# A two-layer graph kernel: node arrays in rotating buffers, a lagged residual, fewer slots and an unrolled loop

### What does this kernel compute?

```python
def l0(h, W, U, w_scale):                 # W = adj
    K = 0.5 * (W + W.T) * sigmoid(U @ U.T)
    d = rsqrt(max(K.sum(-1), 1e-12))
    return w_scale * (K * d[:, None] * d[None, :]) @ h

def l1(h, adj, W, a):
    h = h @ W
    lh = leaky_relu(h, 0.2)
    e = (lh @ a[:64])[:, None] + (lh @ a[64:])[None, :]
    dj = 0.8 * adj + 0.2 * e
    att = softmax(where(dj > 0, dj, -1e12), axis=0)      # over the first node index
    return relu(att @ h)

x = x + l0(relu(layernorm(x)), adj, U, w_scale)
x = x + l1(relu(layernorm(x)), adj, W, a)
```

### What does the change do?

The node array of a graph sits in one of three rotating buffers (`nodes`) from its load to its store, and both residuals are added in place by VectorE: that of layer 0 in 16 instructions that also give the row sums, that of layer 1 one step later, at j = 1. The sum over lone nodes is 32 small matrix multiplications of `hidden` with `flag`, and enters as the bias of the copy of `acc1`. The transposed rows have two slots (`LEFTS = 2`), so on TensorE the multiplication of row r - 2 stands ahead of the transposes of row r. The degree sum of row r - 1 is an activation on ScalarE, placed behind the copies of row r; VectorE only clamps, the second row of a j later than before. Tiles are kept in the order in which the transposes back deliver them (`AT`), so the copies that reordered them are gone. The loop over steps is unrolled on all engines. The arithmetic is the same.

```diff
 ADJT_SLOTS = 4
...
-LEFTS = 3
...
-AGG_T, ACTIV_T, LEAKY_T, X1_NEW = 0, ROW, 3 * ROW, 4 * ROW
-assert X1_NEW + ROW <= LEFT_ROW
+AGG_T, ACTIV_T, LEAKY_T, ACC_T = 0, ROW, 2 * ROW, LEFT_ROW - ROW
...
-        x_in = sb("x_in", ROW)
+        nodes = [sb(f"nodes{i}", ROW) for i in range(NODE_SLOTS)]
         x_norm = sb("x_norm", ROW)
-        x1 = sb("x1", ROW)
...
             def load_x(b):
-                sp.dma_start(x_in[:, :], x[b, :, :]).then_inc(s_x, 16)
+                if b >= NODE_SLOTS:
+                    sp.wait_ge(s_stored, 16 * (b - NODE_SLOTS + 1))
+                sp.dma_start(nodes[b % NODE_SLOTS][:, :], x[b, :, :]).then_inc(s_x, 16)
+            def store_out(b):
+                sp.wait_ge(s_drained, work_base(b + 1) + (W_OUT if b + 1 < BATCH else 0) + 2)
...
                     sum_unit(b, n)
-            def add_layer0(b):
-                pool.wait_ge(s_deg, TILES * (b + 1))
-                nc.gpsimd.tensor_tensor(deg_out[:, :], deg_inv[:, :],
...
-                    d = lone_sum[:, :] if w == CH else hidden[:, 0:w]
-                    nc.gpsimd.tensor_tensor(d, hidden[:, 0:w], hidden[:, w:2 * w],
-                                            ALU.add).then_inc(s_lsm if w == CH else s_lone, 1)
-                    n, w = n + 1, w // 2
-            def add_layer1(b, relu_at):
...
-                    pool.wait_ge(s_sum, len(UNITS) * (b + 1) + SUM_IN[4][-1] + 1)
-                nc.gpsimd.tensor_tensor(x1[:, :], x1_next, one[:, 0:1].to_broadcast([P, ROW]),
-                                        ALU.mult).then_inc(s_x1m, 1)
             def step(b, l0, more):
                 for j in range(1, TILES):
                     if l0:
                         for r in ROWS_AT.get(j, []):
                             row(b + 1, r, SUM_IN.get(r, []))
-                    if j == 2:
-                        move_x1(b)
...
+                    center(2 * (b + 2), nodes[(b + 2) % NODE_SLOTS][:, :])
                 if more:
-                    sum_unit(b + 2, SUMS_AHEAD_END[0])
...
                                                deg_part[:, col:col + 1]).then_inc(s_k, 1)
-            def degree(b, r):
-                if r >= 1:
-                    dve.wait_ge(s_drained, work_base(b) + TURN_AT[r] + TURNS[r])
-                dve.wait_ge(s_k, len(UNITS) * b + UNITS_OF[r][-1] + 1)
-                first = 6 * r + (1 if r >= UNIT else 0)
-                nc.vector.tensor_reduce(deg[:, r:r + 1], deg_part[:, first:6 * r + 2 + TURNS[r]], AX_X,
-                                        ALU.add).then_inc(s_degp, 1)
+            def clamp_degree(b, r):
                 dve.wait_ge(s_degp, TILES * b + r + 1)
                 nc.vector.tensor_scalar(deg[:, r:r + 1], deg[:, r:r + 1], 1e-12, None, ALU.max).then_inc(s_degc, 1)
...
-            def mean(n, source):
-                nc.vector.tensor_reduce(ln_mean[:, :], tch(source), AX_X, ALU.add).then_inc(s_lsum, 1)
-                dve.wait_ge(s_lsum, n + 1)
+            def add_layer0(b):
+                x1 = nodes[b % NODE_SLOTS]
+                dve.wait_ge(s_x, 16 * (b + 1))
+                dve.wait_ge(s_deg, TILES * (b + 1))
+                for m in range(2):
+                    dve.wait_ge(s_filled, work_base(b) + W_AGG + m + 1)
+                    for t in range(8):
+                        n = 8 * m + t
+                        x1_made = nc.vector.scalar_tensor_tensor(
+                            x1[:, n * CH:(n + 1) * CH], bank(W_AGG + m)[:, t * CH:(t + 1) * CH], deg_inv[:, n:n + 1],
...
+            def add_layer1(b, base):
+                res = nodes[b % NODE_SLOTS]
+                for m in range(2):
+                    dve.wait_ge(s_filled, base + m + 1)
+                    r = res[:, m * HALF:(m + 1) * HALF]
+                    nc.vector.scalar_tensor_tensor(r, bank(base + m), 0.0, r, ALU.max, ALU.add).then_inc(s_drained, 1)
...
                     if rows and ended[0] >= 0:
-                        degree(b + 1, ended[0])
+                        clamp_degree(b + 1, ended[0])
                     logits(b, j)
-                    if rows[1:] and ended[1] >= 0:
-                        degree(b + 1, ended[1])
+                    if j == J_OUT and b > 0:
+                        add_layer1(b - 1, work_base(b) + W_OUT)
+                    if l0 and j == J_X1:
+                        add_layer0(b + 1)
                     if l0 and j == J_CENTER:
-                        dve.wait_ge(s_x1, b + 2)
-                        mean(2 * (b + 1) + 1, x1_next)
+                        mean_x1(b + 1)
                     if j >= 2:
                         masked(b, j - 1, (0, 1))
                     if l0 and j == TILES - 1:
                         leaky(b + 1)
                     if l0 and j == J_NORM:
                         variance(2 * (b + 1) + 1)
+                    if rows[1:] and ended[1] >= 0:
+                        clamp_degree(b + 1, ended[1])
                     if rows:
                         make_k(b + 1, K_IN.get(rows[0], []))
...
-                if r == 3 and not (isinstance(b, int) and b == 0):
-                    act.wait_ge(s_stored, 16 * b)
-                if r == 5 and not (isinstance(b, int) and b == 0):
-                    act.wait_ge(s_x1m, b)
+                if r == 1:
...
+            def degree(b, r):
+                act.wait_ge(s_drained, work_base(b) + TURN_AT[r] + TURNS[r])
+                act.wait_ge(s_k, len(UNITS) * b + UNITS_OF[r][-1] + 1)
+                first = 6 * r + (1 if r >= UNIT else 0)
+                width = 2 + TURNS[r] - (first - 6 * r)
+                nc.scalar.activation(deg_copy[:, 0:width], deg_part[:, first:first + width], ACT.Identity,
+                                     accum_out=deg[:, r:r + 1]).then_inc(s_degp, 1)
             def row_begin(b, r):
...
                 if r < TILES:
                     left_row(b, r, REST)
+                if r >= 1 and r - 1 < TILES:
+                    degree(b, r - 1)
             def agg_out(b):
...
-            def to_nodes(dest, n_static, m):
-                d = dest[:, m * HALF:(m + 1) * HALF].rearrange("p (h k c) -> p k h c", h=2, c=CH)
-                s = bank(n_static).rearrange("p (k h c) -> p k h c", k=4, c=CH)
-                return d, s
...
+                nc.scalar.activation(weighed[j % 2][:, :], hidden[:, AT[j] * CH:(AT[j] + 1) * CH], ACT.Copy,
                                      scale=total_inv[:, j:j + 1]).then_inc(s_hz, 1)
             def acc1_out(b):
-                act.wait_ge(s_acc1, b + 1)
-                nc.scalar.activation(left[:, LEAKY_T:LEAKY_T + ROW], acc1[:, :], ACT.Copy).then_inc(s_hpt, 1)
+                act.wait_ge(s_mm1, TILES * (b + 1))
+                act.wait_ge(s_lmean, b + 1)
+                nc.scalar.activation(left[:, ACC_T:ACC_T + ROW], acc1[:, :], ACT.Identity,
+                                     bias=lone_mean[:, 0:1]).then_inc(s_hpt, 1)
+            def lone_out(b):
+                act.wait_ge(s_lone, b + 1)
...
-                for m in range(2):
-                    act.wait_ge(s_filled, base + k + m + 1)
-                    d, s = to_nodes(left[:, AGG_T:AGG_T + ROW], k + m, m)
-                    nc.scalar.activation(d, s, ACT.Relu).then_inc(s_drained, 1)
             def step(b, l0, more):
...
             def row(b, r, between=None):
+                if r >= 2:
+                    multiply_row(b, r - 2, range(CHUNKS))
                 if r < TILES:
                     turn_row(b, r, FIRST)
                 if between is not None:
                     between()
-                elif r >= 2:
-                    multiply_row(b, r - 2, (0, 1))
                 if r < TILES and TURNS[r] > 2:
                     turn_row(b, r, REST)
-                if r >= 2:
-                    multiply_row(b, r - 2, range(CHUNKS) if between is not None else (2, 3))
             def turn_back(base, k0, region):
...
-            def gather_lone(b):
-                pe.wait_ge(s_lsm, b + 1)
-                for q in range(CHUNKS):
-                    m = pe.matmul(chunk_of(acc1, q), lone_sum[:, :], uniform[:, 0:1].to_broadcast([P, CHUNK]),
-                                  start=False, stop=True)
-                m.then_inc(s_acc1, 1)
+            def gather_lone(b, l0):
+                pe.wait_ge(s_const, 1)
+                pe.wait_ge(s_flag, b + 1)
+                pe.wait_ge(s_agg, b + 2 if l0 else b + 1)
+                for half in range(2):
+                    for j in range(TILES):
+                        m = pe.matmul(acc0[half * CH:(half + 1) * CH, 0:2], hidden[:, j * CH:(j + 1) * CH],
+                                      flag[:, j:j + 2], start=(j == 0), stop=(j == TILES - 1))
+                m.then_inc(s_lone, 1)
             def step(b, l0, more):
...
+                step(b, b + 1 < BATCH, b + 2 < BATCH)
 def kernel(x, adj, L0_gnn_U, L0_gnn_w_scale, L1_gnn_W, L1_gnn_a):
```

(133 more changed lines are left out.)

83 lines of the change are left out of this document (25 added, 58 removed).

### What did one profiled run look like?

The page is one execution under the profiler, slowest core; times in us unless marked ns, Lnnn a source line. Parts: engine busy times, 40 slices in busy tenths (PEclk is TensorE's granted clock), DMA queues, the critical chain, the costliest instruction groups (busy, mean ns, idle before and its releaser), DMA issues. The chain is left out here.

```text
span 1287.3 us, 16602 instructions
## 1 busy us (share of the span) xinstructions
PE 874.8 (68%) x3888; PEld 371.5 (29%) x3888; DVE 1106.8 (86%) x2386; ACT 672.4 (52%) x1546; POOL 825.8 (64%) x454
## 2 busy tenths in 40 slices
PE   7792579465885578655795658856687468957554
PEld 3341234132331224212341323313243123413111
DVE  4624898998989899898989989898998999897994
ACT  5351357552674447553485536654376444855553
POOL 5959865678657766667656786577675877632002
PEclk9896799687995889877997879959898779969667
DMA  6857467755586556665567555866557746443550
GB/s 221 287 169 304 154 227 278 287 211 222 172 340 222 212 204 244 262 249 205 208 262 284 202 229 199 314 224 245 205 207 268 280 171 246 163 163 131 202 189 34
DMA packets 48647, 286.31 MB, mean 222 GB/s; under 512 B 5408, under 2 KB 7584, under 8 KB 21920
## 3 DMA queue, kind: packets, MB, share of 16 engines
q1 hardware_dynamic: 48560, 285.50, 60.1%
HBM read 281.28 MB, written 4.19 MB: 222 GB/s over the span
## 5 line engine op out<-in xcount | busy, mean ns | idle before, releaser
L707 ACT ACTIVATE exps<-adjt,low 128x512 f32<-128x512 f32 x512 | 337.8, 688 | 174.9 <-DVE adjt L505 174.7
L313 POOL TENSOR_TENSOR k_rows<-pair 128x1024 f32<-128x1024 f32 (+1 forms) x192 | 370.9, 1941 | 27.7 <-PE work L828 19.9
L924 PE MATMUL acc<-adjt,weighed 128*64 128x512 f32 x1024 | 302.2, 724 | 119.4 <-ACT weighed L718 119.2
L505 DVE SCALAR_TENSOR_TENSOR adjt<-adjt,dst,exps 128x512 f32<-128x512 f32 x512 | 361.6, 743 | 19.8 <-ACT exps L707 15.5
L495 DVE CUSTOM_DVE_ANT_0 adjt<-adjt,src_row 128x2048 f32<-128x2048 f32 x128 | 335.8, 2623 | 38.1 <-issue 23.0
L322 POOL TENSOR_TENSOR deg_inv<-deg,minus_half 128x1 f32<-128x1 f32 x128 | 189.7, 1483 | 169.1 <-DVE deg L470 169.0
L456 DVE CUSTOM_DVE_ANT_0 k_rows<-k_rows,gate 128x1024 f32<-128x1024 f32 (+1 forms) x192 | 260.5, 1380 | 29.6 <-POOL k_rows L313 24.8
L849 PE MATMUL acc<-k_rows,scaled 128*64 128x512 f32 (+3 forms) x640 | 184.2, 585 | 50.8 <-ACT scaled L633 50.8
L849 PE MATMUL acc<-left,scaled 128*64 128x512 f32 (+3 forms) x576 | 159.0, 540 | 39.6 <-ACT scaled L633 39.5
L623 ACT ACTIVATE left<-work 128x512 f32<-128x512 f32 (+3 forms) x288 | 147.6, 517 | 45.5 <-PE work L828 34.7
L828 PE MATMUL work<-cst,k_rows 128*128 128x128 f32 x960 | 147.4, 288 | 24.8 <-ACT left L623 11.1
(11 more groups left out here) (63 smaller groups left out, 815.9 us busy)
## 6 DMA issues: line engine op xcount, KB each, us to landing
adjt<-adj_t SPq DMA_DIRECT2D x128, 1024.0 KB, 5.1
pair<-adj_pairs SPq DMA_DIRECT2D x80, 1024.0 KB, 5.2
pair<-adj_pairs SPq DMA_DIRECT2D x16, 896.0 KB, 5.0
pair<-adj_pairs SPq DMA_DIRECT2D x16, 768.0 KB, 6.1
pair<-adj_pairs SPq DMA_DIRECT2D x16, 640.0 KB, 4.0
pair<-adj_pairs SPq DMA_DIRECT2D x16, 512.0 KB, 3.7
pair<-adj_pairs SPq DMA_DIRECT2D x16, 384.0 KB, 3.3
x_in<-x_rows SPq DMA_DIRECT2D x8, 512.0 KB, 6.5
```

The lines of the kernel that those rows point to most:

```text
L313: nc.gpsimd.tensor_tensor(k_rows[:, at:at + w], p[:, 0:w], p[:, w:2 * w], ALU.add).then_inc(s_sum, 1)
L505: nc.vector.scalar_tensor_tensor(a, a, dst[:, j:j + 1], exps[:, (q % 2) * CHUNK:(q % 2 + 1) * CHUNK], ALU.is_lt, ALU.mult, part_sum[:, 4 * ...
L707: nc.scalar.activation(exps[:, (q % 2) * CHUNK:(q % 2 + 1) * CHUNK], adjt[j % ADJT_SLOTS][:, q * CHUNK:(q + 1) * CHUNK], ACT.Exp, bias=low ...
L924: m = pe.matmul(chunk_of(acc1, q), weighed[j % 2][:, :], adjt[j % ADJT_SLOTS][:, q * CHUNK:(q + 1) * CHUNK], start=(j == 0), stop=False)
```

### How long did it take before?

| what | value |
|---|---|
| time, median of 3 runs | 1290.06 us (1289.6 to 1292.84) |
| the profiled execution, its span | 1287.3 us |
| mean granted TensorE clock | 0.844 of full speed |
| busy: VectorE / TensorE / GpSimd / ScalarE | 1106.8 / 874.8 / 825.8 / 672.4 us |
| GpSimd: sums of blocks (L313), 192 | 370.9 us |
| GpSimd: power of a degree (L322), 128 | 189.7 us, 1.483 us each |
| GpSimd: residuals, their factors and the copy of `x1` (L335, L339, L342, L375, L383), 8 each | 14.0, 15.5, 18.8, 29.9, 15.1 us |
| GpSimd: sum over lone nodes (L360, L367) | 18.5, 31.9 and 6.9 us |
| VectorE: degree sum (L467) and clamp (L470), 128 each | 19.7 and 19.7 us |
| VectorE: waits of L467 for ScalarE | 34.8 us in total |
| ScalarE: scaled features (L633), 128 | 44.4 us, 0.347 us each |
| TensorE: transposes (L828), 960 | 147.4 us |

### Did it help?

The edit cost 36.5% of the run time.

The changed kernel takes 1762.76 us (median of 4 runs, 1756.55 to 1763.77) against 1291.01 us before (4 runs, 1289.6 to 1292.84). The ratio is 1.3645, with a 95% interval of 1.362 to 1.3671: slower by 472 us.

What follows compares the result with a forecast made beforehand. VectorE was taken to bound the kernel, busy 1106.8 of 1287.3 us. From 1290, plus 335 for chain and batch 0, minus 75 of gains, came 1550, taken as 1530 us for overlap, between 1370 and 1620.

Steps and rivals of the forecast that it cites:

- The chain through every row: Layer-0 rows: clamp, power, scaled features, multiplication, transposes, copies, exponentials and degree sum wait in turn through every single row; 7.5 to 9 us each.
- what the chain adds to a step: Seven j with two layer-0 rows: 15 to 17 us instead of 8.8, about 45 us a step, 315 over seven.
- The multiplication: TensorE's link of the row chain: (184.2 + 159.0) / 128 = 2.7 us a row.
- Transposes and copies: Link of the row chain on TensorE and ScalarE: about 1.2 us until the first bank, more behind it, 0.60 a copy.
- Batch 0: The first graph's layer 0, before any layer 1: may add 20 us.
- The gains: Given back: about 25 us at loop turns, perhaps 30 on VectorE from less GpSimd work, about 20 from late chain and residual.
- the overlap with later rows' work: Part of the row chain overlaps with later rows' work, so 1530 us was taken instead of the sum of 1550.
- The other side: Queue slack keeps the row chain hidden within 8.8 us a j and gains stand alone: 1225 us; chance of faster 0.19.

### Why the prediction had the direction but not the size

The prediction was 1530 us (1370 to 1620), slower with a chance of 0.79; measured were 1762.76 us. It foresaw the main cause and took it for half of what it costs.

**The main cause.** Two orders close a ring of waits through each layer-0 row: ScalarE sums the degree of row r - 1 only behind the copies of row r, and TensorE transposes row r only behind the multiplication of row r - 2, which needs that row's degree. Put alone into the kernel before (1288.11 us), the late degree sum made 1368.09 us, the multiplication first with two slots 1488.38 us, and both together 1782.87 us; all of the change makes 1762.76 us. Moving only the degree sum forward in the changed kernel gave 1490.61 us. (In the kernel before, the late degree sum came with its move to ScalarE and a later clamp of a j's second row; in the changed kernel only its place in the queue was moved. With three slots the multiplication first alone made the same as with two, 1488.46 us.)

**The chain through every row: right.** VectorE's wait at its clamp is 616.5 us, at 127 of 128 rows; it was 34.8 us at the degree sum before.

**The term that was mis-sized: what the chain adds to a step.** Predicted were 7.5 to 9 us a row, 15 to 17 for two instead of 8.8, and from this about 45 us a step, 315 over seven steps. Measured were 66 us a step, 462 over seven (527.6 us became 990.1). Two things were too small in it. The 45 us are 6.4 us more in each of seven j, so 15.2 us for two rows, the low end of the prediction's own range; measured were 17.7 us on average, 8.3 more than the 9.4 of before, a row length at the high end of the range. And all eight j with two rows grew, not seven. The longest rows are outside the range: at j = 6 of step 1 two rows took 11.8 and 7.6 us, 19.4 together, where the kernel before took 7.5. Two links are longer than they were priced:

- The multiplication was set at 2.7 us from the mean of the kernel before. Its groups now give (238.1 + 266.0) / 128 = 3.9 us. The clock is behind this: in the row of 11.8 us TensorE had stood idle for 5.24 us, and the granted clock in the stretch behind is 0.50; in the next row, 2.56 us after its last work, it is 1.00 (columns: length, busy us and counts of TensorE, its weight loads, VectorE, ScalarE and GpSimd, then clock, DMA share, GB/s; the changed kernel).

```profile
501.00:505.50 4.50, 4.32 (x13) 1.84 (x14) 0.69 (x4) 0.13 (x1) 0.98 (x1) 0.50 0.10 29
505.50:509.60 4.10, 3.31 (x18) 1.51 (x16) 0.00 (x0) 3.21 (x10) 0.00 (x0) 0.94 0.00 0
509.60:513.50 3.90, 2.13 (x12) 1.02 (x13) 3.09 (x12) 0.35 (x2) 2.03 (x2) 1.00 0.22 36
```

  At half the clock the multiplication took 3.7 us (501.18 to 504.92), at the full one 2.0 (511.37 to 513.36). In this trace a long stall goes with the low clock every time, a short one only at times: 49 multiplications stand behind 5 to 6 us of idle time, and all ran at a mean granted clock of 0.50 to 0.58; of the 51 groups of multiplications behind 2 to 3 us, 23 ran above 0.95 and the others lower, one at 0.55 behind the same 2.56 us (720.65 to 724.10). Over the kernel the multiplications cost 504.1 - 343.2 = 161 us more, nearly all of them on the chain: about a third of the loss, an estimate, since no run held the clock fixed. The Trainium skill ("TensorE: Matmul & The Clock Gate", "What's actually happening") describes this as a gate with the two levels 1.2 and 2.4 GHz, which activity releases; the two stretches agree with both levels.
- Transposes and copies were set at about 1.2 us "until the first bank and more behind it". From the first transpose to the degree sum it was 4.5 us in the row of 11.8 us: the copy of the third bank stands behind the exponentials (1.30 us) in ScalarE's queue, and its transposes behind a layer-1 gather (1.94 us) in TensorE's.

**Batch 0.** The first graph's layer 0, which runs before any layer 1, was given 20 us. Its rows run with nothing to hide behind: the first logits of step 0 started at 135.38 us before and at 189.87 us after, 54.5 us later. That is a ninth of the loss, and the same cause: in the kernel before with both orders they started at 188.71 us, with the late degree sum alone at 140.77, with the multiplication first alone at 152.62.

**The gains: too large.** 75 us were credited to the end of the loop, to less GpSimd work and to a shorter end of a step. Both orders without the rest of the change took 1782.87 us, with it 1762.76: 20 us. The turns of the steps did become 44.5 us shorter (119.7 to 75.2 us over seven), but the stretches with two rows a j are 24 us longer than with both orders alone (990.1 us against 965.8). One thing that stands there newly is VectorE's wait of 30.3 us in all for the last residual's transposes, at j = 1 of the next step. The 16 small additions on VectorE cost 26.8 us in all (0.28 us each, in part overlapping), with 10.9 us of accumulator reads, but stand at j = 11, and the stretch from j = 9 on hardly changed (390.3 to 393.1 us). VectorE's logits take 2.48 us instead of 2.62 and the gate units 1.12 instead of 1.38, together 69 us of its busy time; 28 of these came with the two orders alone, so at most 41 are from less GpSimd work. VectorE is no longer what the kernel waits for, so they became idle time.

**What the miss of 233 us is made of.** About 147 us are the chain in the steps, 34 batch 0, 33 the gains (42 us came outside these two, instead of 75), and 20 the overlap with later rows' work that the prediction took off at its end and that did not come.

**The other side** (slack hides the chain, 1225 us): the waits of 34.8 us for the degrees before were not slack that the chain could use. The small wait shows only that the old order had no chain there; with the late degree sum alone the clamps already waited 178.3 us.

**Where the experiments missed.** With the ring opened at the degree sum, 1250 to 1350 us were expected and 1490.61 measured. The remaining 202 us are for the most part of queue order, as the multiplication first alone costs the kernel before 200 us: ScalarE stands up to 4.9 us at a copy whose transposes come behind the multiplication, and the exponentials behind it, with all inputs ready, cannot pass; VectorE waits 252.1 us for them. The Trainium skill ("PSUM — Partial Sum Buffer", "Engine vs sequencer instructions") calls the queues of ScalarE, VectorE and GpSimd strict first-in-first-out, and the trace agrees: in the kernel before with the multiplication first a pair of exponentials starts at 407.56 us, right behind the copies, though the masks that it needed ended at 403.4 us. A third slot did not help with that order (1488.46 us), and early transposes without a third slot helped by 47 us (1443.42 us).

### What carries over to other kernels?

Before you move an operation to another engine's queue, or behind another one in it, write down what stands ahead of it there and follow each back: if the path returns to the same row's or the last row's result, the pipeline has become a ring, and its time is the latency once around, whatever the busy shares say. Two reorderings that cost 80 and 200 us alone cost 495 together; try them apart. When sizing such a ring, take TensorE's work at its lower clock where the ring makes it wait as long as here (5 us a turn), and count everything that stands in the queue between two links.

### What did the runs show of the hardware that was not expected?

- The granted clock falls within the ring and makes it longer: it was 0.50 to 0.58 behind each of the 49 idle times of 5 to 6 us before a multiplication, and anything from 0.50 to 1.00 behind those of 2 to 3 us. The mean fell from 0.844 to 0.78, and to 0.763 with both orders in the kernel before.
- The power of one degree on GpSimd ends 0.4 us behind the VectorE instruction that it starts with, if this one is the logits or a gate unit, so its time depends on its neighbour: 2.63 us beside the logits (498.12 us; they take 2.29 us from 498.05), 1.06 us beside a gate unit (509.87 us; 0.81 us from 509.71), and 0.55 us beside a mask (256.57 us), whose exponentials come from PSUM. A clamp just ahead of the logits costs the ring 2.1 us against the last of these. The Trainium skill ("SBUF — State Buffer", "SBUF: two separate sides") says that the port pair of VectorE and GpSimd is an exclusive lock for the whole instruction, and names as one case a VectorE instruction with two inputs in SBUF beside a GpSimd one that reads SBUF. The three times agree: logits and gate units have two such inputs, a mask has one.
